# An unread 256-column bf16 matmul in each step of a two-layer recurrence

## The chip, the cores and the metric

The kernel runs on the 8 cores of one Trainium2 chip, each core with one sequence of the batch and no exchange between cores. The metric is the device time in microseconds of the slowest core.

## The reference, cut to what matters

Four blocks follow one another on an input of 8 x 512 x 128: a memory-filter block, six layers of local attention with feed-forward, a recurrent block, and a mixture of experts, each with a layer norm behind it. The change lies in the recurrent block, whose core is:

```python
def lru_layer(x, Wi, Wif, Whf, bhf, h0):
    ni = jnp.tanh(jnp.einsum('btd,hd->bth', x, Wi))
    fi = jnp.einsum('btd,hd->bth', x, Wif)
    def step(h, inp):
        ni_t, fi_t = inp
        g = jax.nn.sigmoid(h @ Whf.T + bhf + fi_t)
        h_next = h + g * (jnp.tanh(ni_t) - h)
        return (h_next, h_next)
    _, hs = jax.lax.scan(step, h_init, ...)
    return hs
for i in range(2):
    h = lru_layer(h, lWi[i], lWif[i], lWhf[i], lbhf[i], l_init_hidden[i])
```

Each of the 512 steps of a layer needs the one before it: a product of a 128-vector with a 128 x 128 matrix, a sigmoid and a blend.

## The kernel before, in words

Stages one and two (filter, attention layers) fill the first 640 us and are not touched. The third stage, `stage_recurrence`, holds the recurrent block and the experts. It has one instruction list for each engine, all written out over the same loop `for s in range(SEQ + LAG)` with SEQ = 512 and LAG = 21. In step s layer 0 (n = 0) works at time t = s and layer 1 (n = 1) at t = s - 21 (`cells(s)`), so from s = 21 to 511 both layers advance in one step.

One cell is three links that follow one another. TensorE (PE) adds the product of the state with the recurrent weights to a column of PSUM: `product` (L1318) does it as four fp32 matmuls of 32 weight columns with one moving column, each of which the trace shows as two weight loads and two matmuls, so eight records of each kind. ScalarE (ACT, L1550) takes a sigmoid of the column, and VectorE (DVE, L1810) makes the next state with a two-element scan, which raises `v_done[n]`. PE waits for it (`pe.wait_ge(v_done[n], t + 1)`) at the head of the next step. The columns of layer 0 lie in the PSUM tiles a0first and a0rest, those of layer 1 in chunks of CH = 16 steps in turn in a1even and a1odd, of which columns 0 to 15 are used here and 0 to 255 by some experts at the end.

Behind the two products PE has in its queue:

- in 4 steps of 16 (s % 16 = 0 to 3, "making" steps) one more call of `product` with 16 moving columns, which prepares the next chunk of layer 1 (bias, input, forget gate, hidden part);
- in the other 12 what `beside(s, early, late, mixed)` gives: one operation or none. `early` prepares the next 128 inputs (norms at L81, L94, L115, products at L1337 to L1349), `late` finishes 128 outputs and does router and shared expert (L1357 to L1394), and `mixed(0)` runs the eight experts on the first half (L1406 picks gates, L1412, L1419 and L1420, L1430).

Two-record fp32 matmuls of 128 weight columns, single-record matmuls in float32r (L1412, L1420) and bf16 matmuls (L1380, L1406, L1419) occur there. PE works its queue in order, so the next step's product stands behind all of these. After the loop, `end` does the last late part and the experts of the second half.

Of the kernel before, what the change touches and what calls it, by code (L numbers as in the profile page):

```python
# [33 lines left out]
def need(eng, sem, value):  # L34

    if value > 0:
        eng.wait_ge(sem, value)
# [1029 lines left out]
def stage_recurrence(nc, ins, keep):  # L1067
# [11 lines left out]
    CH = 16  # L1079
# [32 lines left out]
    HALF = SEQ // 2  # L1112
# [12 lines left out]
    with ExitStack() as ctx:  # L1125
# [72 lines left out]
        a1 = [f.ps("a1even", [P, BANK]), f.ps("a1odd", [P, BANK])]  # L1198
# [32 lines left out]
        def unit(src, u):  # L1231
            return src[:, u * P:(u + 1) * P]
# [4 lines left out]
        def cells(s):  # L1237

            return [(n, s - LAG * n) for n in range(2) if 0 <= s - LAG * n < SEQ]

        def making(s, at):

            r, k = divmod(s, CH)
            return r - 1 if r >= 1 and k == at and r <= NCH else None

        def column(n, t):

            if n == 0:
                return a0[0][:, t:t + 1] if t < P else a0[1][:, t - P:t - P + 1]
            return a1[t // CH % 2][:, t % CH:t % CH + 1]  # L1250

        def inputs0(u):

            return a0[0][:, 0:P] if u == 0 else a0[1][:, (u - 1) * P:u * P]

        def beside(s, early, late, mixed):

            if s not in TICK:
                return
            tick = TICK[s]  # L1260
            u, k = divmod(tick, EARLY)
            if u + 1 < UNITS:
                early(u + 1, k)
            for u, at in enumerate(LATE_AT):
                if 0 <= tick - at < LATE:
                    late(u, tick - at)
            if 0 <= tick - MIXED_AT < MIXED:
                mixed(0, tick - MIXED_AT)
# [45 lines left out]
        def _(pe):  # L1314
            def product(out, weights, src, start, stop):

                for m in range(0, P, COLS):
                    last = pe.matmul(out[m:m + COLS, :], weights[:, m:m + COLS], src, start=start, stop=stop, skip_group_check=True)  # L1318
                return last

            def early(u, k):
                if k == MEAN:
                    pe.wait_ge(summed_in, u + 1)
                    before.pe_mean(pe, 2 * u + 1, u + 1, total[:, :])
                if k == VAR:
                    before.pe_var(pe, 2 * u + 1)
                if k == SPREAD:
                    before.pe_spread(pe, 2 * u + 1)
                if k == RMS_VAR:
                    before.pe_var(pe, 2 * u + 2)  # L1330
                if k == RMS_SPREAD:
                    before.pe_spread(pe, 2 * u + 2)
                if k == CANDIDATE:

                    pe.wait_ge(xn_done, u + 1)
                    need(pe, tanh_done[0], 2 * u)
                    pe.matmul(bank[1], w[:, W_I[0], :], unit(xn, u), start=True, stop=True).then_inc(ni_in[0], 1)  # L1337
                if k == ROOT and u == 0:

                    pe.wait_ge(ready, 7)  # L1340
                    pe.matmul(inputs0(0), bias[:, 0, :], keep["ones"][:, :], start=True, stop=False, skip_group_check=True)
                if k == GAIN and u == 0:
                    pe.matmul(a0[1][:, 0:(UNITS - 1) * P].rearrange("p (k t) -> p k t", t=P), bias[:, 0, :],
                              keep["ones"][:, :].unsqueeze(1).broadcast_to([P, UNITS - 1, P]), start=True, stop=False, skip_group_check=True)
                if k == FORGET:
                    pe.matmul(inputs0(u), w[:, W_IF[0], :], unit(xn, u), start=False, stop=False, skip_group_check=True)
                if k == KEEP:
                    pe.wait_ge(tanh_done[0], 2 * (u + 1))
                    pe.matmul(inputs0(u), w[:, W_HF[0], :], unit(tn[:, 0, :], u), start=False, stop=True, skip_group_check=True).then_inc(a_in[0], 1)  # L1349
# [91 lines left out]
            pe.wait_ge(keep["lru_in"], 32)  # L1441
            for k in range(EARLY):
                early(0, k)
            for s in range(SEQ + LAG):
                for n, t in cells(s):

                    pe.wait_ge(v_done[n], t + 1)
                    product(column(n, t), w[:, W_HF[n], :], v[n][:, t:t + 1], False, True).then_inc(a_ps[n], 1)
                r = making(s, AT_BIAS)
                if r is not None:  # L1450
                    product(a1[r % 2][:, 0:CH], bias[:, 1, :], keep["ones"][:, 0:CH], True, False)
                r = making(s, AT_INPUT)
                if r is not None:

                    pe.wait_ge(h_made, r + 1)
                    steps = slice(r * CH, (r + 1) * CH)
                    product(ni1[:, steps], w[:, W_I[1], :], h0[:, steps], True, True).then_inc(ni_in[1], 1)
                r = making(s, AT_FORGET)
                if r is not None:
                    product(a1[r % 2][:, 0:CH], w[:, W_IF[1], :], h0[:, r * CH:(r + 1) * CH], False, False)  # L1460
                r = making(s, AT_HIDDEN)
                if r is not None:

                    pe.wait_ge(tanh_done[1], 2 * (r + 1))
                    product(a1[r % 2][:, 0:CH], w[:, W_HF[1], :], tn[:, 1, r * CH:(r + 1) * CH], False, True).then_inc(a_in[1], 1)
                beside(s, early, late, mixed)
# [482 lines left out]
```

## Time and profile before

| | |
|---|---|
| time before, median of 3 runs | 1143.42 us (1143.19 to 1144.41) |
| span of the profiled execution, slowest core (6) | 1141.9 us |
| spans of the other cores | 1136.2 to 1141.0 us |
| first product of the recurrence on core 6 | at 657.7 us |
| stretch in which both layers advance | 674.4 to some 1085 us |

The span runs from the first to the last instruction of a core; the runs' time is 1.5 us longer than this execution's span. Times in rows are microseconds unless marked ns, and always of core 6 unless the row says otherwise. PEclk is the clock granted to TensorE, 1.00 for 2.4 GHz and 0.50 for 1.2 GHz. A matmul record's end is modelled and holds the time through the array, so records overlap.

### The profile page before, as it was taken

The page shows a single profiled execution, that of the slowest core. Times are in us where ns is not written, and L with a number is a line of the kernel's source. Part 1 is how long each engine was busy: PE and PEld are TensorE (multiplying, and loading weights), DVE is VectorE, ACT ScalarE, POOL GpSimd, SP SyncE. Part 2 cuts the span into 40 slices and gives each one's busy share as a digit, 9 for nine tenths or more (in the row PEclk, how much of TensorE's full clock was granted, in tenths as well). Part 3 has the DMA queues.
Part 4 walks back from the last instruction along what each step waited for, and adds up shares of the span by engine and source line. Part 5 has one row for each costly group of instructions (what it writes and reads, how often), then busy time and mean ns, then how long its engine had stood idle before and what let it go on. Part 6 is the DMA issues. An engine that isn't in the chain of part 4 may idle for free. (4 is left out here: it accounts for less than half of the span.)

```text
span 1141.9 us, 37421 instructions; the slowest of 8 cores (1136.2 to 1141.9 us)
## 1 busy us (share of the span) xinstructions
PE 932.2 (82%) x14858; PEld 739.2 (65%) x14858; DVE 710.5 (62%) x2660; ACT 658.1 (58%) x2513; POOL 443.6 (39%) x378
## 2 busy tenths in 40 slices
PE   7489999999999999999998667556656768886755
PEld 3368788788878878878887545445544546665534
DVE  6687888888878788787773233433434444444435
ACT  0257887888868888887887224333334344443323
POOL 0487777677667776766762100400000000000002
PEclk9569999999989999998999655555555555555557
DMA  3212102102112110210000200000000000000000
GB/s 101 65 22 68 50 11 80 50 11 72 25 39 55 32 50 11 80 50 10 11 11 10 81 2 3 3 3 3 3 3 3 3 3 3 3 3 7 3 1 5
DMA packets 16109, 30.06 MB, mean 26 GB/s; under 512 B 4008, under 2 KB 7360, under 8 KB 15936
## 3 DMA queue, kind: packets, MB, share of 16 engines
q1 hardware_dynamic: 15936, 27.68, 8.9%
q8 instruction: 118, 1.93, 0.7%
q14 instruction: 55, 0.45, 0.1%
HBM read 21.12 MB, written 0.26 MB: 19 GB/s over the span
## 5 line engine op out<-in xcount | busy, mean ns | idle before, releaser
L1810 DVE TENSOR_TENSOR_SCAN sb_rec_state<-sb_rec_factor,sb_rec_state 128x2 f32<-128x2 f32 x1024 | 150.7, 172 | 254.8 <-ACT sb_rec_factor L1550 253.9
L1318 PE MATMUL ps_rec_a0rest<-sb_rec_state,sb_keep_lru_w 128*32 128x1 f32 x3072 | 109.8, 202 | 91.1 <-DVE sb_rec_state L1810 90.9
L679 ACT ACTIVATE sb_lay_prob<-ps_lay_bankS,sb_lay_nmax,sb_lay_rn 128x128 f32<-128x128 f32 x384 | 171.8, 467 | 4.8 <-DVE sb_lay_nmax L937 4.4
L1550 ACT ACTIVATE sb_rec_factor<-ps_rec_a0rest 128x1 f32<-128x1 f32 x384 | 66.2, 172 | 185.7 <-PE ps_rec_a0rest L1318 185.3
L1318 PEld LDWEIGHTS ps_rec_a0rest<-sb_rec_state,sb_keep_lru_w 128*32 128x32 f32 x3072 | 77.1, 140 | 140.2 <-DVE sb_rec_state L1810 127.8
L785 POOL TENSOR_TENSOR sb_lay_rn<-sb_lay_floor,sb_keep_power 128x8 f32<-128x8 f32 x96 | 158.2, 1648 | 6.1 <-DVE sb_lay_floor L917 3.8
L438 PE MATMUL ps_lay_bankA<-sb_lay_wqkv,sb_lay_xs 128*128 128x512 f32 x432 | 144.1, 444 | 18.0 <-DVE sb_lay_rotb L885 10.4
L793 POOL TENSOR_TENSOR sb_lay_rot<-sb_lay_rot,sb_lay_rotb 128x512 f32<-128x512 f32 x96 | 123.6, 1288 | 23.8 <-DVE sb_lay_rotb L885 23.8
L505 PE MATMUL ps_lay_bankS<-sb_lay_kT,sb_lay_qT 64*128 64x128 f32 x768 | 113.7, 289 | 0.0
L505 PEld LDWEIGHTS ps_lay_bankS<-sb_lay_kT,sb_lay_qT 64*128 64x128 f32 x768 | 95.0, 191 | 26.7 <-issue 26.7
L642 ACT ACTIVATE sb_lay_sq<-ps_lay_bankA 128x512 f32<-128x512 f32 x96 | 58.2, 607 | 67.2 <-PE ps_lay_bankA L438 66.9
L384 POOL TENSOR_TENSOR sb_lay_prob<-sb_lay_prob,sb_lay_rsum 128x512 f32<-128x512 f32 x48 | 50.5, 1052 | 119.3 <-DVE sb_lay_rsum L945 119.3
L438 PEld LDWEIGHTS ps_lay_bankA<-sb_lay_wqkv,sb_lay_xs 128*128 128x128 f32 x432 | 74.5, 200 | 32.1 <-DVE sb_lay_rotb L885 14.1
L103 POOL TENSOR_TENSOR sb_rec_behind_rstd<-sb_rec_behind_var,sb_keep_power 128x1 f32<-128x1 f32 x4 | 2.2, 547 | 227.2 <-DVE sb_rec_behind_var L99 227.2
L679 ACT ACTIVATION_READ_ACCUMULATOR sb_lay_prob<-ps_lay_bankS,sb_lay_nmax,sb_lay_rn 128x1 f32 x384 | 81.6, 212 | 0.0
L926 DVE TENSOR_REDUCE sb_lay_smax<-ps_lay_bankS 128x4 f32<-128x512 f32 x96 | 65.3, 680 | 18.8 <-PE ps_lay_bankS L514 15.7
L1318 PE MATMUL ps_rec_a1odd<-sb_rec_state,sb_keep_lru_w 128*32 128x1 f32 x2048 | 69.4, 195 | 8.7 <-DVE sb_rec_state L1810 8.7
L1596 POOL TENSOR_TENSOR sb_rec_acc<-sb_rec_acc,sb_rec_term 128x256 f32<-128x256 f32 x16 | 12.3, 769 | 153.3 <-DVE sb_rec_term L1770 153.3
L885 DVE TENSOR_TENSOR sb_lay_rotb<-ps_lay_bankA,sb_lay_tab 128x256 f32<-128x256 f32 x192 | 71.6, 415 | 0.0
L1318 PE MATMUL ps_rec_a1even<-sb_rec_state,sb_keep_lru_w 128*32 128x1 f32 x2048 | 68.8, 194 | 3.5 <-DVE sb_rec_state L1810 3.4
L1318 PE MATMUL ps_rec_a0first<-sb_rec_state,sb_keep_lru_w 128*32 128x1 f32 x1024 | 36.6, 202 | 41.0 <-DVE sb_rec_state L1810 40.5
L879 DVE TENSOR_TENSOR sb_lay_rot<-ps_lay_bankA,sb_lay_tab 128x512 f32<-128x512 f32 x96 | 65.6, 683 | 3.1 <-ACT sb_lay_sq L642 3.1
(271 smaller groups left out, 2238.8 us busy)
## 6 DMA issues: line engine op xcount, KB each, us to landing
sb_keep_wraw<-att_wqkv SPq DMA_DIRECT2D x36, 256.0 KB, 6.3
sb_lay_vmix<-sb_lay_vtok SPq DMA_DIRECT2D x48, 128.0 KB, 2.3
sb_lay_wo<-att_wo SPq DMA_DIRECT2D x6, 512.0 KB, 3.9
sb_lay_w<-ffn_w SPq DMA_DIRECT2D x6, 384.0 KB, 4.3
sb_rec_we<-moe_w SPq DMA_DIRECT2D x3, 512.0 KB
sb_lay_w<-ffn_w SPq DMA_DIRECT2D x6, 192.0 KB, 4.1
sb_lay_scale<-att_scale SPq DMA_DIRECT2D x6, 128.0 KB, 5.7
sb_keep_lru_w<-lru_w SPq DMA_DIRECT2D x1, 576.0 KB, 7.5
```

The lines of the kernel that those rows point to most:

```text
L438: last = pe.matmul(bank[:, :], xs[a][:, i % 2, :], wqkv[c][:, j, :], start=(n == 0), stop=(n == 2))
L505: last = pe.matmul(bank[:, k * P:(k + 1) * P], qT[rows, pair, :], kT[rows, pair, i % 2, :], start=False, stop=k == HQ - 1 and u == 0, skip ...
L642: act.activation(sq[:, j % 2, :], bankA[j % 2][:, :], ACT.Square).then_inc(sq_done, 1)
L679: last = act.activation(prob[:, place, :], bankS[q % 2][:, k * P:(k + 1) * P], ACT.Exp, bias=nmax[:, place:place + 1], scale=rn[:, i % 2, ...
L785: pool.tensor_tensor(rn[:, i % 2, j, :], floor[:, i % 2, j, :], keep["power"][:, 0:1].broadcast_to([P, HB]), ALU.pow).then_inc(rn_done, 1)
L793: pool.tensor_tensor(rot[:, i % 2, j, :], rot[:, i % 2, j, :], rotb[:, j % 2, :], ALU.add).then_inc(added, 1)
L879: dve.tensor_tensor(rot[:, i % 2, j, :].rearrange("p (h e) -> p h e", e=DH), part, cos, ALU.mult).then_inc(rot_cos, 1)
L885: last = dve.tensor_tensor(rotb[:, j % 2, :].rearrange("p (h e) -> p h e", e=DH)[:, :, a:a + H2], part[:, :, c:c + H2], sin, ALU.mult)
L926: dve.tensor_reduce(smax[:, heads], bankS[q % 2][:, :].rearrange("p (h e) -> p h e", e=P), AX.X, ALU.max, negate=True).then_inc(smax_done, 1)
L1318: last = pe.matmul(out[m:m + COLS, :], weights[:, m:m + COLS], src, start=start, stop=stop, skip_group_check=True)
L1550: act.activation(factor[n][:, 1, t:t + 1], column(n, t), ACT.Sigmoid, scale=-1.0).then_inc(kept[n], 1)
L1810: dve.tensor_tensor_scan(state[n][:, BEFORE:TO, t + 1], factor[n][:, :, t], state[n][:, V:TO + 1, t], 0.0, ALU.mult, ALU.add).then_inc(v_d ...
```

## The change

PE gets 448 more matmuls, one behind layer 1's product in each step whose t % 16 is at least 2, and two more ahead of the loop. Each has the 128 x 128 bf16 identity as weights and 256 columns of the bf16 attention mask as moving data; it writes columns 256 to 511 of that a1 tile which layer 1 is not using in this chunk. No instruction waits for it, it waits for none, and nobody reads what it writes. The two ahead of the loop start the sums there. No other engine's list changes.

```diff
+            for k in range(2):
+                pe.matmul(a1[k][:, HALF:2 * HALF], keep["ident16"][:, :], keep["mask"][:, 1, 0:HALF], start=True, stop=True,
+                          skip_group_check=True)
             for s in range(SEQ + LAG):
                 for n, t in cells(s):
 
                     pe.wait_ge(v_done[n], t + 1)
                     product(column(n, t), w[:, W_HF[n], :], v[n][:, t:t + 1], False, True).then_inc(a_ps[n], 1)
+                    if n and t % CH >= 2:
+                        pe.matmul(a1[(t // CH + 1) % 2][:, HALF:2 * HALF], keep["ident16"][:, :], keep["mask"][:, 1, 0:HALF],
+                                  start=False, stop=True, skip_group_check=True)
                 r = making(s, AT_BIAS)
```

## Rows read from the trace of the kernel before

**Rows 1.** The page: share of engines, then the span in 40 slices.
```profile
PE 932.2 (82%) x14858; PEld 739.2 (65%) x14858; DVE 710.5 (62%) x2660; ACT 658.1 (58%) x2513; POOL 443.6 (39%) x378
...
PEclk9569999999989999998999655555555555555557
```

**Rows 2.** Chain that ended last, 780 to 810 us, by line.
```profile
by line: PE ps_rec_a0rest L1318 33.8%; ACT sb_rec_factor L1550 13.9%; DVE sb_rec_state L1810 13.4%; issue 6.9%; PE ps_rec_bank L1391 4.9%; PE ps_rec_bank L1387 4.8%; PE ps_rec_a1odd L1318 2.6%; PE ps_rec_a0first L1394 2.4%; PE ps_rec_bank L
```

**Rows 3.** Timeline of a plain step: start, length, engine, line, idle time before.
```profile
814.73 0.28 PE L1318 MATMUL ps_rec_a0rest<-sb_rec_state,sb_keep_lru_w 128*32 128x1 f32 x8 [0.38 <-DVE sb_rec_state L1810]
...
815.51 0.29 PE L1318 MATMUL ps_rec_a0rest<-sb_rec_state,sb_keep_lru_w 128*32 128x1 f32 x8 [0.38 <-DVE sb_rec_state L1810]
```

**Rows 4.** Timeline of a step with one bf16 matmul of 256 columns.
```profile
925.65 0.28 PE L1318 MATMUL ps_rec_a0rest<-sb_rec_state,sb_keep_lru_w 128*32 128x1 f32 x8 [0.37 <-DVE sb_rec_state L1810]
...
925.99 0.10 PEld L1406 LDWEIGHTS ps_rec_bank<-sb_rec_gates,sb_rec_pick 128*128 128x128 bf16 x1
925.99 0.40 PE L1406 MATMUL ps_rec_bank<-sb_rec_gates,sb_rec_pick 128*128 128x256 bf16 x1
...
926.42 0.14 PEld L1318 LDWEIGHTS ps_rec_a0rest<-sb_rec_state,sb_keep_lru_w 128*32 128x32 f32 x3 [0.33 <-DVE sb_rec_state L1810]
```

**Rows 5.** Timeline of PE: bf16 and float32r matmul in one step, then float32r alone.
```profile
944.43 0.28 PE L1318 MATMUL ps_rec_a0rest<-sb_rec_state,sb_keep_lru_w 128*32 128x1 f32 x8 [0.38 <-DVE sb_rec_state L1810]
...
944.76 0.40 PE L1419 MATMUL ps_rec_bank<-sb_rec_gates,sb_rec_b3pick 128*128 128x256 bf16 x1
944.80 0.56 PE L1420 MATMUL ps_rec_bank<-sb_rec_xpart,sb_rec_we2part 128*128 128x256 f32 x1
945.30 0.29 PE L1318 MATMUL ps_rec_a0rest<-sb_rec_state,sb_keep_lru_w 128*32 128x1 f32 x8
...
946.13 0.23 PE L1318 MATMUL ps_rec_a0rest<-sb_rec_state,sb_keep_lru_w 128*32 128x1 f32 x4
```

**Rows 6.** Timeline of PE: bf16 and fp32 matmul in one step, then fp32 alone.
```profile
953.34 0.29 PE L1318 MATMUL ps_rec_a0rest<-sb_rec_state,sb_keep_lru_w 128*32 128x1 f32 x8
...
954.42 0.29 PE L1318 MATMUL ps_rec_a0rest<-sb_rec_state,sb_keep_lru_w 128*32 128x1 f32 x8
...
955.47 0.23 PE L1318 MATMUL ps_rec_a0rest<-sb_rec_state,sb_keep_lru_w 128*32 128x1 f32 x4
```

**Rows 7.** Groups by line, 676 to 1085 us: records, busy time, mean ns.
```profile
L1412 PE MATMUL ps_rec_bank<-sb_rec_xpart,sb_rec_we0part 128*128 128x256 f32 x24 | 13.9, 579 | 0.0
L1420 PE MATMUL ps_rec_bank<-sb_rec_xpart,sb_rec_we2part 128*128 128x256 f32 x24 | 13.8, 573 | 0.0
L1430 PE MATMUL ps_rec_a0first<-sb_rec_hs,sb_rec_we 128*128 128x128 f32 x32 | 11.9, 475 | 0.0
...
L1419 PE MATMUL ps_rec_bank<-sb_rec_gates,sb_rec_b3pick 128*128 128x256 bf16 x8 | 3.2, 396 | 0.0
...
L94 PE MATMUL ps_rec_bank<-sb_keep_mean,sb_rec_behind_sq 128*128 128x1 f32 x6 | 1.8, 361 | 0.0
```

**Rows 8.** Timeline of PE in a making step, its last product included.
```profile
791.67 0.29 PE L1318 MATMUL ps_rec_a0rest<-sb_rec_state,sb_keep_lru_w 128*32 128x1 f32 x8 [0.38 <-DVE sb_rec_state L1810]
...
791.91 0.29 PE L1318 MATMUL ps_rec_a1odd<-sb_keep_ones,sb_rec_bias 128*32 128x16 f32 x8
...
792.45 0.28 PE L1318 MATMUL ps_rec_a0rest<-sb_rec_state,sb_keep_lru_w 128*32 128x1 f32 x8 [0.25 <-DVE sb_rec_state L1810]
```

**Rows 9.** Windows: stretch, busy time of PE, PEld, DVE, ACT, POOL, then PEclk.
```profile
800.00:850.00 50.00, 31.41 (x1147) 24.65 (x1141) 20.81 (x159) 19.47 (x138) 0.00 (x0) 0.50 0.01 3
940.00:1020.00 80.00, 68.84 (x1733) 51.04 (x1732) 38.53 (x219) 34.61 (x217) 4.47 (x6) 0.50 0.01 3
```

**Rows 10.** Groups by line, 250 to 300 us, where PEclk is 1.00.
```profile
L564 PE MATMUL ps_lay_bankW<-sb_keep_mean,sb_lay_ysq 128*128 128x1 f32 x6 | 1.1, 260 | 0.0
```

**Rows 11.** Timeline around the first product of the recurrence.
```profile
656.58 0.80 PE L1349 MATMUL ps_rec_a0first<-sb_rec_tn,sb_keep_lru_w 128*128 128x128 f32 x2 [0.28 <-ACT sb_rec_tn L1475]
...
657.70 0.29 PE L1318 MATMUL ps_rec_a0first<-sb_rec_state,sb_keep_lru_w 128*32 128x1 f32 x8 [0.32 <-DVE sb_rec_state L1614]
```

## The prediction, made before the change was run

> **What bounds the kernel now.** I read the page first: in the last 17 of 40 slices PEclk shows 5, save for a 7 in the very last, and all engines are less busy than before [rows 1]. That is the recurrence, and TensorE runs it at 1.2 GHz. Then the chain that ended last: in 780 to 810 us it goes round the products at L1318, the sigmoid at L1550 and the scan at L1810 (33.8, 13.9 and 13.4%), with full matmuls of the side work between (L1387, L1391, L1394) [rows 2]. So the time of this stage is a sum over steps, and a step has one of two lengths. In a plain step PE starts the product of layer 0 at 814.73 and the next at 815.51: 0.775 us, in which PE waited 0.38 us for the scan [rows 3]. There the loop of three engines bounds, and PE has spare time. In a step with a full fp32 matmul behind the products the next product starts 1.05 us after the last (954.42 to 955.47) and waits for no scan: there PE's queue bounds [rows 6]. The question is then how much of PE's time an added matmul takes in each kind of step, and whether the clock answers to it.
>
> **The change in a plain step.** The trace has the added instruction already, in form and place: L1406 is a bf16 load of 128 x 128 and one matmul of 256 columns, behind both products. Load and matmul start at 925.99, the matmul's record ends at 926.39 and the next product's load starts at 926.42, after 0.33 us of waiting for the scan [rows 4]. The step takes 0.77 us (925.65 to 926.42), as a plain one. So in the some 200 plain steps of the two-layer stretch the added matmul costs nothing; the wait for sigmoid and scan covers it. How near it comes: the float32r record from 944.80 to 945.36 was followed by a product at 945.30, so a product may start 0.06 ahead of the recorded end [rows 5]. Then the added matmul frees the array at +0.68 us of a step of 0.775, about 0.1 us early. Without that cover each nanosecond past it would be paid some 200 times. The 20 steps at the end in which layer 1 runs alone have only one product ahead, so more room: nothing.
>
> **In a step that PE's queue bounds.** Here the added matmul stands ahead of the side work. Its own array time: a bf16 record of 256 columns lasts 396 ns [rows 7], and 256 columns at 1.2 GHz are 0.213 us of it. But it need not cost 0.213: behind a float32r matmul alone the next product starts 0.83 us after the last (945.30 to 946.13), behind bf16 plus float32r 0.87 (944.43 to 945.30) [rows 5]. The bf16 matmul adds 0.03 to 0.04 there, as the long fp32 load of the next one goes on beneath it. With fp32 work it is the same: 1.08 us with the bf16 matmul (953.34 to 954.42), 1.05 without [rows 6]. I take 0.034 for each.
>
> How many: rows 7 give 48 float32r records, of which 8 stand with a bf16 one (L1419), so 40 steps. Pairs of fp32 records with full weights are 76: 16 of L1430 (32 records) and, counted by the same view, 60 of its other lines (18 of the shared expert, 42 of norms, inputs and outputs); 5 of the 16 stand with L1406, so 71. The condition t % 16 >= 2 keeps 14 of 16: 35 and 62 steps. Together 97 x 0.034 = 3.3 us.
>
> **Where a bf16 matmul already stands.** In 8 + 5 steps, some 11 with the condition, the load beneath which the matmul could hide is already hidden. The added one then pays its columns, 0.213 us: 11 x 0.213 = 2.3 us. Bounds: 0.10 if more overlaps (1.1 us), 0.24 if the load shows too (2.6 us). The 3 steps with L1406 alone go past their room of 0.1 by some 0.1: 0.3 us.
>
> **In making steps.** 120 of them have the added matmul ahead of a third product. Today the third product starts 0.24 into the step and its record lasts 0.29, with 0.25 us of wait before the next step's product [rows 8]. With the added matmul it starts at +0.68, and its eight records keep PE for 0.10 to 0.15 (0.29 less the some 0.2 that a one-column record of the products lasts). That ends at +0.78 to 0.83 against 0.775. So a step pays 0 to 0.05 us. No row has a column-sliced product behind a full matmul with a third to follow; the nearest is the product at 945.30 that follows one without loss [rows 5], so I take a value near the low end, 0.01: 1.2 us, between 0 and 6. What the making product delays is needed some 12 steps later, so nothing waits.
>
> **The rest.** The two matmuls ahead of the loop stand between L1349 and the first product: 0.80 us from 656.58, then the product at 657.70 [rows 11]. Two records of 0.396 set off by 0.21 end at some 657.94, less 0.06, so the product slips 0.2 us, once. The side work's results come 0.2 us later in their step; ACT and DVE take them one or more steps later, behind the next cell, so I count nothing. The added matmul writes a PSUM tile that ACT does not read in that chunk.
>
> **The clock.** The stretch 940 to 1020 us has a matmul of 256 columns and full weights, or more, in most of its steps (48 float32r, 16 fp32 pairs, 16 bf16 in 96 steps), and PE busy for 68.84 of 80 us; its granted clock is 0.50 [rows 7, 9]. A plain step with the added matmul becomes what those steps are now. So I forecast 1.2 GHz in the whole two-layer stretch. Only for 940 to 1020 with the added matmuls on top has the trace no like. The Trainium skill, page "TensorE: Matmul & The Clock Gate", section "Part 1: The HAM clock gate", says that the throttled state is the default and activity releases it. By that rule more matmuls might set the clock free, and the sum would be that of the second rival (1082 us) in place of 1150; rows 9 show a busier stretch than the plain one (31.41 of 50 us) that it did not set free.
>
> **Sum.** 3.3 + 2.3 + 0.3 + 1.2 + 0.2 = 7.3 us; some 9 of the loaded steps end in a longer wait for ACT or DVE that takes their part up (0.3 us and what hides behind it, say 0.8). That leaves 6.5. The profiled execution, 1141.9 us in span, becomes 1148.4; the runs' median lies 1.5 above it, 1143.4, and becomes 1149.9, 0.57% slower. Low bound: nothing in making steps and 0.10 at the doubled ones, 4.1 us, 1147.5. High bound: 0.05 in making steps and 0.24 at the doubled ones, 12 us, 1155.5.
>
> **Rivals.**
>
> *The clock opens throughout* (ends faster). The same form, fp32 with one column and full weights, lasts 361 ns at 1.2 GHz (L94) and 260 at 2.4 (L564), 0.72 of it [rows 7, 10]. From first load to the end of the product's last matmul are 0.29 us in each step; 0.72 of that saves 0.08 over 490 steps, 39 us. The loaded steps fall to the loop's length: the stretch of 410 us has 490 steps of 0.837, which is 30 us over 490 x 0.775, of which 8 are long waits; 22 us go. 1143.4 - 61 = 1082. It decides from the point at which the added matmuls raise the granted clock and hold it while each takes half its time. For it: PE's share rises in 448 steps. Against: 940 to 1020 [rows 9].
>
> *The clock opens only from 940 to 1020.* 96 steps of 0.70 and 3 us of waits are 70 in place of 84 us: 14 less, with 4 us of cost outside: some 1133. For it: nothing in the trace is as dense at 0.50 as this stretch would be. Against: at 2.4 GHz the matmuls fill less of a step.
>
> *Nothing is paid.* The queue's loads overlap even more than here and making steps have room: 1143.4 to 1145. For: rows 4. Against: rows 5 and 6 show a price in 13 steps.
>
> *The whole matmul is paid wherever PE bounds.* No overlap: 108 steps x 0.24 = 26 us, 120 making steps x 0.05 = 6: 1175. Against: rows 5.
>
> **How the numbers follow.** My forecast, 1147.5 to 1155.5, gets 0.72; nothing paid 0.13; clock open throughout 0.05, in part 0.06; the whole matmul 0.04. 1149.9 is the likeliest. A range from 1142 to 1156 leaves out both clock cases and the last rival, 0.15. About 0.2% (2.3 us) is what a measurement of this kernel can tell from no change. Faster by more: 0.11. Within: 0.13 and a low edge of my own case, 0.14. Slower: 0.75.
>
> **What the profile after would show.** PEclk 5 in slices 24 to 38; a step with nothing but the added matmul of 0.77 to 0.78 us; L1412 steps of 0.87 in place of 0.83; fp32 steps of 1.08; L1419 steps of 1.08 in place of 0.87; making steps of at most 0.79. What would make me wrong: a granted clock of 1.00 anywhere in 675 to 1085 us; plain steps over 0.78; making steps of 0.82 and more, which would put the time near 1155.

## The result, and the profile after

The changed kernel takes 1148.26 us, the median of 6 runs (1146.83 to 1150.14); the kernel before, run beside it on the same chip, 1143.31 us (6 runs, 1140.87 to 1144.41). The ratio is 1.0045, with a 95% interval of 1.0035 to 1.0055: slower by 0.35 to 0.55%, some 5 us. In some executions, of the kernel before too, the cores of one die (cores 0 to 3, or 4 to 7) show a lower granted clock and take longer (the kernel before took 1209.01 and 1222.80 us in 2 of 17 runs beside experiments one to four), and the ratios leave these out. The forecast was 1149.9. The profiled execution after has a span of 1145.0 us on its slowest core, core 0, against 1141.9 before; the eight cores lie between 1141.7 and 1145.0.

The page after, the engines' shares and the row of the granted clock, to be held against [rows 1]:

```profile
PE 1024.9 (90%) x15238; PEld 779.2 (68%) x15308; DVE 710.4 (62%) x2660; ACT 658.9 (58%) x2513; POOL 443.2 (39%) x378
...
PEclk9589999999989999989999555555555555555557
```

PE is busy 93 us longer, and the clock's row shows 5 in all of slices 24 to 39. (Slice 23 is 6 before and 5 after; the last one is 7 in both.) The groups of the added matmul in the two-layer stretch, 674 to 1088 us (shape, records, busy us and mean ns of one, then idle time ahead of them):

```profile
L1453 PE MATMUL ps_rec_a1odd<-sb_keep_mask,sb_keep_ident 128*128 128x256 bf16 x219 | 86.7, 396 | 0.0
L1453 PE MATMUL ps_rec_a1even<-sb_keep_mask,sb_keep_ident 128*128 128x256 bf16 x210 | 83.2, 396 | 0.0
```

So 429 records of the added matmul have 396 ns each, 170 us by the record, and the kernel is some 5 us longer. Two windows, with the columns of [rows 9]:

```profile
800.00:850.00 50.00, 45.43 (x1202) 29.51 (x1202) 20.98 (x157) 19.78 (x138) 0.00 (x0) 0.50 0.02 4
940.00:1020.00 80.00, 77.14 (x1714) 54.98 (x1712) 37.13 (x210) 32.97 (x206) 4.44 (x6) 0.50 0.01 3
```

PE went from 31.41 to 45.43 of 50 us and from 68.84 to 77.14 of 80 us, both still at a granted clock of 0.50. The chain that ended last, 780 to 810 us, by line:

```profile
by line: PE ps_rec_a0rest L1318 27.6%; PE ps_rec_a1even L1453 12.0%; PE ps_rec_a1odd L1453 8.8%; DVE sb_rec_state L1816 8.1%; ACT sb_rec_factor L1556 7.9%; PE ps_rec_a1odd L1318 6.4%; PE ps_rec_a1even L1318 6.2%; issue 4.2%; PE ps_rec_bank 
```

Against [rows 2] the share of L1318 writing a0rest fell from 33.8 to 27.6%, that of the sigmoid from 13.9 to 7.9 and that of the scan from 13.4 to 8.1. L1453 has 20.8%. The chain now passes through the added matmul, although it costs next to nothing there: in a plain step two ways of nearly the same length run side by side, and the chain shows one of them. A share in the chain is not a price.

The steps themselves, on PE (start, length, line). A plain step, then one with the making product:

```profile
815.76 0.40 PE L1453 MATMUL ps_rec_a1odd<-sb_keep_mask,sb_keep_ident 128*128 128x256 bf16 x1
816.21 0.28 PE L1318 MATMUL ps_rec_a0rest<-sb_rec_state,sb_keep_lru_w 128*32 128x1 f32 x8
...
816.98 0.28 PE L1318 MATMUL ps_rec_a0rest<-sb_rec_state,sb_keep_lru_w 128*32 128x1 f32 x8
...
817.30 0.40 PE L1453 MATMUL ps_rec_a1odd<-sb_keep_mask,sb_keep_ident 128*128 128x256 bf16 x1
817.63 0.31 PE L1318 MATMUL ps_rec_a1odd<-sb_keep_ones,sb_rec_bias 128*32 128x16 f32 x8
817.76 0.28 PE L1318 MATMUL ps_rec_a0rest<-sb_rec_state,sb_keep_lru_w 128*32 128x1 f32 x8
```

From product to product 0.77 us (816.21 to 816.98), as in [rows 3]; the added matmul's record ends at 816.16 and the next product starts at 816.21. In the making step the third product starts 0.65 into the step and the next step's product 0.78 after the last, while the third product's record has still 0.18 us to run.

A step with the added matmul, a bf16 and a float32r one, then a step with the added one and float32r:

```profile
943.57 0.28 PE L1318 MATMUL ps_rec_a0rest<-sb_rec_state,sb_keep_lru_w 128*32 128x1 f32 x8
...
943.90 0.40 PE L1453 MATMUL ps_rec_a1odd<-sb_keep_mask,sb_keep_ident 128*128 128x256 bf16 x1
944.09 0.42 PE L1419 MATMUL ps_rec_bank<-sb_rec_gates,sb_rec_b3pick 128*128 128x256 bf16 x1
944.16 0.56 PE L1420 MATMUL ps_rec_bank<-sb_rec_xpart,sb_rec_we2part 128*128 128x256 f32 x1
944.65 0.29 PE L1318 MATMUL ps_rec_a0rest<-sb_rec_state,sb_keep_lru_w 128*32 128x1 f32 x8
...
944.98 0.40 PE L1453 MATMUL ps_rec_a1odd<-sb_keep_mask,sb_keep_ident 128*128 128x256 bf16 x1
...
945.52 0.29 PE L1318 MATMUL ps_rec_a0rest<-sb_rec_state,sb_keep_lru_w 128*32 128x1 f32 x8
```

1.08 us (0.87 before) and 0.87 us (0.83 before) [rows 5]. And a pair of fp32 records:

```profile
954.12 0.29 PE L1318 MATMUL ps_rec_a0rest<-sb_rec_state,sb_keep_lru_w 128*32 128x1 f32 x8
...
954.64 0.64 PE L1430 MATMUL ps_rec_a0first<-sb_rec_hs,sb_rec_we 128*128 128x128 f32 x2
955.21 0.29 PE L1318 MATMUL ps_rec_a0rest<-sb_rec_state,sb_keep_lru_w 128*32 128x1 f32 x8
```

1.09 us against 1.05 [rows 6]; the median of all such steps is 1.08. In all steps of one kind together, with the interval from one layer-0 product to the next taken in both traces (slowest core of each), step by step:

| kind of step | steps | change of one | sum |
|---|---|---|---|
| plain, with the added matmul | 195 | +2 ns (775 ns in both, by the median) | 0.5 us |
| making | 120 | +4 ns | 0.5 us |
| float32r alone | 28 | +31 ns | 0.9 us |
| fp32 pair | 59 | +29 to 30 ns | 1.7 to 1.8 us |
| bf16 beside float32r or fp32 | 10 | +214 ns | 2.1 us |
| L1406 or another light one alone | 5 | +36 ns | 0.2 us |
| a long wait in the step | 11 | | -0.2 us |
| without the added matmul | 62 | | -0.1 |

They sum to some 5.6 us. The first and the last layer-0 product of the loop are 426.75 us apart before (657.70 to 1084.45) and 432.36 after (655.04 to 1087.40): 5.6 again, which the runs' medians give as 5.0.

### The profile page after: what moved, and what is told of

It reads as the page before. It is cut to its first block and busy times, and to the rows that moved or that the text cites. A ratio compares the mean times of both kernels' runs of the same rounds, so it can differ in the third digit from the quotient of the medians.

```text
span 1145.0 us, 38251 instructions; the slowest of 8 cores (1141.7 to 1145.0 us)
## 1 busy us (share of the span) xinstructions
PE 1024.9 (90%) x15238; PEld 779.2 (68%) x15308; DVE 710.4 (62%) x2660; ACT 658.9 (58%) x2513; POOL 443.2 (39%) x378
## 5 line engine op out<-in xcount | busy, mean ns | idle before, releaser
L1318 PEld LDWEIGHTS ps_rec_a0rest<-sb_rec_state,sb_keep_lru_w 128*32 128x32 f32 x3072 | 77.2, 140 | 90.0 <-DVE sb_rec_state L1816 76.1
L1318 PE MATMUL ps_rec_a0rest<-sb_rec_state,sb_keep_lru_w 128*32 128x1 f32 x3072 | 109.2, 201 | 20.1 <-DVE sb_rec_state L1816 12.9
L1453 PE MATMUL ps_rec_a1odd<-sb_keep_mask,sb_keep_ident 128*128 128x256 bf16 x224 | 88.7, 396 | 0.0
L1453 PE MATMUL ps_rec_a1even<-sb_keep_mask,sb_keep_ident 128*128 128x256 bf16 x224 | 88.7, 396 | 0.0
L1318 PE MATMUL ps_rec_a1odd<-sb_rec_state,sb_keep_lru_w 128*32 128x1 f32 x2048 | 69.4, 195 | 4.1 <-DVE sb_rec_state L1816 4.0
L1318 PE MATMUL ps_rec_a1even<-sb_rec_state,sb_keep_lru_w 128*32 128x1 f32 x2048 | 68.7, 193 | 1.0 <-DVE sb_rec_state L1816 1.0
```

The source lines that it names most:

```text
L1453: pe.matmul(a1[(t // CH + 1) % 2][:, HALF:2 * HALF], keep["ident16"][:, :], keep["mask"][:, 1, 0:HALF], start=False, stop=True, skip_group ...
```

## The experiments

Theory 1 is that of the forecast: the clock stays at 1.2 GHz, the added matmul hides in the plain steps, and costs its part of PE's queue in the loaded ones, little where a long weight load can go on beneath it. The rivals were a price spread over plain steps, a price of the whole matmul wherever PE bounds, and a clock that the added work opens. The result of every added matmul stays unread, so no kernel here computes less than the one before, or anything else.

**One: the added matmul left out of the steps with side work.** SIDE is the list of those steps, by number.

```
-                    if n and t % CH >= 2:
+                    if n and t % CH >= 2 and s not in SIDE:
```

> The added matmul stays in plain and making steps and is left out of the steps in which PE has other side work behind its products (a fixed list of some 135 steps). Theory (the price is paid where PE's queue bounds, and the wait for sigmoid and scan covers the rest): 1143.3 to 1144.5 us, no measurable change against before; steps with a float32r matmul back at 0.83 us, fp32 pairs at 1.05, doubled ones at 0.87. Rival (the added matmuls cost everywhere a little, by PE's instruction stream or by PSUM writes): two thirds of the added matmuls are still there, so some 3 of the 5 us stay, 1146.5 us.

Measured: 1142.59 us beside 1143.30, ratio 0.9994 (0.9985 to 1.0003). The whole slowdown is gone, with the added matmul still in the plain and making steps. Loaded steps are back at their length, here two with float32r and no added matmul, 0.84 us apart (core 4):

```profile
950.81 0.29 PE L1318 MATMUL ps_rec_a0rest<-sb_rec_state,sb_keep_lru_w 128*32 128x1 f32 x8
...
951.14 0.58 PE L1412 MATMUL ps_rec_bank<-sb_rec_xpart,sb_rec_we0part 128*128 128x256 f32 x1
951.65 0.29 PE L1318 MATMUL ps_rec_a0rest<-sb_rec_state,sb_keep_lru_w 128*32 128x1 f32 x8
```

Plain steps are 2 to 4 ns and making steps 2 to 9 ns longer than before, 1.2 us at most and within what the ratio can tell. The price stands in the steps with side work.

**Two: the same matmul behind the side work of its step.** As many matmuls in the same steps; only the place in PE's queue differs.

```
-                    if n and t % CH >= 2:
-                        pe.matmul(a1[(t // CH + 1) % 2][:, HALF:2 * HALF], keep["ident16"][:, :], keep["mask"][:, 1, 0:HALF],
-                                  start=False, stop=True, skip_group_check=True)
...
                 beside(s, early, late, mixed)
+                t = s - LAG
+                if 0 <= t < SEQ and t % CH >= 2:
+                    pe.matmul(a1[(t // CH + 1) % 2][:, HALF:2 * HALF], keep["ident16"][:, :], keep["mask"][:, 1, 0:HALF],
+                              start=False, stop=True, skip_group_check=True)
```

> The same number of added matmuls, each behind the step's side work and making product instead of ahead of them. Theory (ahead, the matmul costs only 0.03 us because the long fp32 weight load of the side work runs beneath it): behind, no such load is left to cover, and each step with a float32r matmul or an fp32 pair pays the 256 columns, 0.21 us less the room: 0.83 becomes 1.04, 1.05 becomes 1.26. 28 + 62 steps at 0.2 instead of 0.03 give 15 to 17 us more than with the matmul ahead, 1163 to 1166 us; doubled steps stay at 1.08. Rival (a bf16 matmul of 256 columns simply takes little array time): the place does not matter, 1148 us.

Measured: 1166.31 us, ratio 1.0201 (1.0182 to 1.0219). A float32r step now (core 5):

```profile
961.55 0.29 PE L1318 MATMUL ps_rec_a0rest<-sb_rec_state,sb_keep_lru_w 128*32 128x1 f32 x8
...
961.87 0.58 PE L1412 MATMUL ps_rec_bank<-sb_rec_xpart,sb_rec_we0part 128*128 128x256 f32 x1
...
962.26 0.44 PE L1472 MATMUL ps_rec_a1even<-sb_keep_mask,sb_keep_ident 128*128 128x256 bf16 x1
962.62 0.20 PEld L1318 LDWEIGHTS ps_rec_a0rest<-sb_rec_state,sb_keep_lru_w 128*32 128x32 f32 x8 [0.22 <-issue]
962.62 0.29 PE L1318 MATMUL ps_rec_a0rest<-sb_rec_state,sb_keep_lru_w 128*32 128x1 f32 x8
```

1.07 us, where the changed kernel has 0.87 and the kernel before 0.83. By kind, against before: float32r +240 ns, fp32 pairs +217, doubled ones +230, making +4 to 20, plain +2; 23.7 us in all. (The doubled steps were expected to stay at 1.08; by the median they took 1.11.) So 0.03 us is not what such a matmul takes of PE; it is what is left when the load of the float32r or fp32 weights goes on beneath it. The changed kernel's trace shows that load: it starts with the added matmul, whose record runs from 944.98 to 945.38.

```profile
944.98 0.31 PEld L1420 LDWEIGHTS ps_rec_bank<-sb_rec_xpart,sb_rec_we2part 128*128 128x128 f32 x1
```

Behind the side work, the matmul has only the next product behind it. That product's load starts at 962.62, although both scans of its step had ended by 962.38, so it did not go on beneath the matmul, and the full 0.213 us of columns and a little more are paid. What holds that load back is not shown. The Trainium skill ("TensorE: Matmul & The Clock Gate", section "Step-by-step: what each phase is for") says that TensorE draws weight loads ahead of matmuls in flight, so that the next tile's weights load while this one runs. The changed kernel's float32r load at 944.98 agrees; the product's load at 962.62 was not drawn ahead.

**Three: two added matmuls in each step instead of one.**

```
                     if n and t % CH >= 2:
-                        pe.matmul(a1[(t // CH + 1) % 2][:, HALF:2 * HALF], keep["ident16"][:, :], keep["mask"][:, 1, 0:HALF],
-                                  start=False, stop=True, skip_group_check=True)
+                        for _ in range(2):
+                            pe.matmul(a1[(t // CH + 1) % 2][:, HALF:2 * HALF], keep["ident16"][:, :], keep["mask"][:, 1, 0:HALF],
+                                      start=False, stop=True, skip_group_check=True)
```

> Two added matmuls of 256 columns in each of the 448 places instead of one. Theory (a plain step has 0.1 us of room left behind one matmul, a making step almost none, and a step bound by PE pays the columns in full; the clock stays at 1.2 GHz): plain steps of 0.775 become 0.88 to 0.90, making steps 0.95 to 0.99, all loaded ones 0.21 longer: 22 + 24 + 23 = 69 us more than with one, 1215 us (1205 to 1225). Rival (the clock answers to denser work): a granted clock of 1.00 in part of 675 to 1085 us, and a time well below 1200 us.

Measured: 1210.86 us, ratio 1.0595 (1.0581 to 1.0610). A plain step and two windows (core 6):

```profile
850.26 0.29 PE L1318 MATMUL ps_rec_a0rest<-sb_rec_state,sb_keep_lru_w 128*32 128x1 f32 x8
...
851.13 0.29 PE L1318 MATMUL ps_rec_a0rest<-sb_rec_state,sb_keep_lru_w 128*32 128x1 f32 x8
```

```profile
675.00:1100.00 425.00, 406.77 (x8780) 249.27 (x8778) 156.49 (x1050) 142.76 (x983) 20.65 (x32) 0.50 0.01 3
980.00:1080.00 100.00, 98.40 (x1931) 66.70 (x1930) 38.60 (x224) 34.60 (x220) 4.37 (x6) 0.50 0.01 3
```

The plain step is 0.87 in place of 0.775, so the cover of a plain step holds one matmul and not two. Making steps grew by 0.20, float32r steps and fp32 pairs by 0.26, doubled ones by 0.43 against before. Beside the kernel with one matmul, the second costs 0.20 us in a making step and, by the median, its 0.213 in each kind of loaded step. And the clock stayed at 0.50 over the whole stretch, with PE recorded busy for 98.40 of 100 us.

**Four: three unread matmuls in a step, two in one with side work, and more ahead of the loop.** The mechanism of the rival with the open clock, put to the test with enough work.

```
+            def fill(count, tile=0, start=False):
+                for _ in range(count):
+                    pe.matmul(a1[tile][:, HALF:2 * HALF], keep["ident16"][:, :], keep["mask"][:, 1, 0:HALF], start=start,
+                              stop=True, skip_group_check=True)
...
+            ahead = {MEAN: 3, VAR: 1, ROOT: 3, SPREAD: 3, RMS_VAR: 5, RMS_SPREAD: 1, CANDIDATE: 1, FORGET: 1, KEEP: 3}
             for k in range(EARLY):
                 early(0, k)
+                fill(ahead.get(k, 0))
+            STALL = {87: 8, 89: 8, 367: 5, 381: 5, 394: 5, 407: 5, 415: 5, 429: 5, 444: 4, 455: 6, 462: 6}
...
-                    if n and t % CH >= 2:
-                        pe.matmul(a1[(t // CH + 1) % 2][:, HALF:2 * HALF], keep["ident16"][:, :], keep["mask"][:, 1, 0:HALF],
-                                  start=False, stop=True, skip_group_check=True)
+                t = max(s - LAG, 0)
+                fill(6 if s < 8 else STALL.get(s, 2 if s in SIDE else 3), (t // CH + 1) % 2)
```

> Unread matmuls of 256 columns fill PE's gaps: between the operations ahead of the loop (21 of them), six in each of the first 8 steps, then three in a plain or making step, two in a step with side work, four to eight in eleven steps in which PE has long waits. Nothing else changes. Theory of a free clock (dense work ahead of the loop sets the clock to 2.4 GHz and three matmuls in a step, 0.32 us at that clock, hold it): granted clock 1.00 in most of 650 to 1090 us, plain steps of 0.70 us, side-work steps of 0.72 to 0.80, 1090 to 1120 us. Rival (nothing of this kind holds it): the clock is 0.50 in the loop, three matmuls at 0.213 us make a plain step of 1.10 us, and the kernel takes 1280 to 1300 us. Between: the clock opens and falls again at a long wait, after which steps are of the second kind.

Measured: 1232.81 us, the median of 4 runs that lie between 1114.03 and 1238.33, so no interval is given. The cores of one execution tell why: core 0 took 1110.6 us at a mean clock of 0.952, core 1 took 1221.5 at 0.826. Cores 2, 6 and 7 are like core 1 (1236.6, 1213.9 and 1226.5 us), the others like core 0. In two other runs cores 1, 3, 4 and 5, then 3 and 6, took 1221 us and more, so the long cores are not those of one die; in the run of 1114.03 us no core took more than 1112.2. In the profiled execution the clock went to 1.00 at 647 to 659 us on all eight cores and stood there until 725 to 730. Then core 1 (windows with the columns of [rows 9]):

```profile
660.00:718.00 58.00, 57.53 (x1547) 39.42 (x1543) 24.24 (x175) 23.25 (x163) 7.67 (x19) 1.00 0.02 4
718.00:728.00 10.00, 7.12 (x166) 5.14 (x166) 6.46 (x18) 2.63 (x18) 7.15 (x6) 1.00 0.01 3
728.00:748.00 20.00, 20.00 (x379) 11.22 (x376) 5.02 (x38) 5.41 (x40) 0.00 (x0) 0.50 0.01 2
```

```profile
721.96 0.24 PE L1318 MATMUL ps_rec_a0first<-sb_rec_state,sb_keep_lru_w 128*32 128x1 f32 x8 [1.14 <-DVE sb_rec_state L1830]
...
725.38 0.24 PE L1318 MATMUL ps_rec_a0first<-sb_rec_state,sb_keep_lru_w 128*32 128x1 f32 x8 [1.14 <-DVE sb_rec_state L1830]
...
726.17 0.24 PE L1318 MATMUL ps_rec_a0first<-sb_rec_state,sb_keep_lru_w 128*32 128x1 f32 x8
...
728.71 0.29 PE L1318 MATMUL ps_rec_a0first<-sb_rec_state,sb_keep_lru_w 128*32 128x1 f32 x8
...
729.79 0.29 PE L1318 MATMUL ps_rec_a0first<-sb_rec_state,sb_keep_lru_w 128*32 128x1 f32 x8
```

Two steps in which PE waits 1.14 us for a scan, ahead of 721.96 and of 725.38, and soon after the granted clock is 0.50. From there a plain step is 1.08 us long (728.71 to 729.79), for three matmuls at 1.2 GHz do not fit in 0.775, and it is paid for over 300 us: PE is recorded busy for 20.00 of 20 us and the clock does not come back. All eight cores fell to 0.50 at 725 to 730 us. Four got the clock back only at 1049 to 1119 us; the other four had it back after 3 to 7 us. What decides between them is not shown. The two ends, 1110 and 1237 us, are one kernel on cores of one chip. At 1.00 the same loop is faster than any so far, the slow steps too: 0.79 us for an fp32 pair with two unread matmuls (725.38 to 726.17), against 1.05 with none at 0.50 [rows 6].

**Five: the long waits filled as well.** As four, with more matmuls in the steps where PE waits long.

```
-            STALL = {87: 8, 89: 8, 367: 5, 381: 5, 394: 5, 407: 5, 415: 5, 429: 5, 444: 4, 455: 6, 462: 6}
+            STALL = {85: 7, 86: 6, 87: 16, 88: 6, 89: 14, 90: 7, 91: 7, 92: 7, 93: 6, 367: 5, 381: 8, 394: 8, 407: 8, 415: 6, 429: 8,
+                     442: 6, 444: 5, 455: 10, 456: 6, 457: 6, 462: 6}
```

> As the dense fill before, with more unread matmuls where PE waits long: 85 to 89 (7, 6, 16, 6, 14), 90 to 93 (7, 7, 7, 6), and 8 to 10 in the long waits of the experts' steps. In the dense fill four cores kept 2.4 GHz and ended at 1110 to 1112 us; the other four had lost it at 726 to 730 us, in the two steps of 2.4 and 2.1 us at 87 and 89, ran plain steps of some 0.99 us from there, and ended at 1214 to 1237. Theory (the clock is lost where PE has nothing to do in those steps, and work put there holds it or wins it back): all cores at a clock of 0.95 and 1108 to 1115 us, 2.5 to 3% faster than before. Rival (it is chance at which point a core loses the clock): some cores over 1200 us again, and the time with them.

Measured: 1117.74 us, the median of 6 runs (1116.40 to 1131.59), beside 1143.12; ratio 0.9795 (0.9759 to 0.9830). That is 3 us above the range expected. By the median this is the fastest kernel here, ahead of the kernels before and after the change; one of the four runs of experiment four, at 1114.03 us, was shorter still. The cores of the profiled execution lie between 1108.6 and 1114.6 us; in the longest of the six runs two cores took 1129.0 and 1129.8 us at mean clocks of 0.936 and 0.937, so the hold is not firm on every core each time (no trace of that run is kept). The slowest, core 7:

```profile
735.00:940.00 205.00, 204.69 (x5790) 137.00 (x5784) 86.43 (x662) 83.09 (x607) 1.10 (x2) 1.00 0.02 4
```

```profile
725.56 1.92 PE L1444 MATMUL ps_rec_a1odd<-sb_keep_mask,sb_keep_ident 128*128 128x256 bf16 x16
727.54 0.24 PE L1318 MATMUL ps_rec_a0first<-sb_rec_state,sb_keep_lru_w 128*32 128x1 f32 x8
```

```profile
800.85 0.24 PE L1318 MATMUL ps_rec_a0rest<-sb_rec_state,sb_keep_lru_w 128*32 128x1 f32 x8
...
801.11 0.50 PE L1444 MATMUL ps_rec_a1odd<-sb_keep_mask,sb_keep_ident 128*128 128x256 bf16 x3
...
801.58 0.16 PEld L1318 LDWEIGHTS ps_rec_a0rest<-sb_rec_state,sb_keep_lru_w 128*32 128x32 f32 x8 [0.26 <-DVE sb_rec_state L1831]
801.58 0.24 PE L1318 MATMUL ps_rec_a0rest<-sb_rec_state,sb_keep_lru_w 128*32 128x1 f32 x8
```

The long step has 1.92 us of unread matmuls where the kernel before has PE wait, and the next product comes right behind them. On this core the clock stood at 1.00 from 657 to 1077 us, beyond the end of the loop. On all eight it held over 725 to 730 us, where experiment four had lost it on all eight; two cores lost it once for 3.4 us, at 946 and 949 us. That is what speaks for the two waits as the cause. One reservation stands: experiments one to four ran on one chip and five to seven on another, and four's kernel was not run on the second (the kernel before takes 1143.30 and 1143.12 us on the two).

A plain step is 0.73 us, and the scan still ends it: the load of the next product waits for the scan up to 801.58, and by the median of all plain steps 0.05 us pass from the scan's end to the product, as in the kernel before. Experiment six has a step of 0.73 us at this clock too, with no unread matmul in it (layer 0 works alone there, which at half clock takes as long as both layers, 0.77 us). So in a plain step the three unread matmuls cost nothing. From the first to the last layer-0 product are 401.30 us (657.00 to 1058.30), 25.45 less than before: the whole gain of 25.4 us.

**Six: the clock opened as in four, then the one matmul of the changed kernel.** This was to separate "one matmul doesn't open the clock" from "one matmul doesn't hold it".

```
+                t = max(s - LAG, 0)
+                if s < 8 or t % CH >= 2:
+                    fill(6 if s < 8 else 1, (t // CH + 1) % 2)
```

> Fill ahead of the loop and six unread matmuls in each of the first 8 steps, as in the dense fill, then exactly the one matmul per step of the changed kernel. It parts two readings of why the changed kernel stays at 1.2 GHz. Theory 1 (one matmul of 256 columns is not enough to hold the clock either): it is 1.00 up to some 665 to 675 us, falls to 0.50 within the steps before layer 1 begins or soon after, and the time is that of the changed kernel and some 2 us, 1148 to 1153. Theory 2 (one would hold it if only something had opened it): granted clock 1.00 on past 700 us and 1100 to 1125 us.

Measured: 1150.30 us, ratio 1.0056 (1.0041 to 1.0070). Core 0:

```profile
655.00:664.00 9.00, 8.52 (x133) 6.21 (x132) 1.90 (x12) 1.91 (x11) 0.00 (x0) 1.00 0.01 2
...
690.00:1085.00 395.00, 365.27 (x9014) 246.53 (x9014) 171.35 (x1146) 155.37 (x1053) 22.03 (x34) 0.50 0.01 4
```

The clock was open from 654.4 to 664.6 us, and the one matmul a step begins only at 674.69:

```profile
663.46 0.24 PE L1318 MATMUL ps_rec_a0first<-sb_rec_state,sb_keep_lru_w 128*32 128x1 f32 x8 [0.18 <-DVE sb_rec_state L1831]
...
664.92 0.29 PE L1318 MATMUL ps_rec_a0first<-sb_rec_state,sb_keep_lru_w 128*32 128x1 f32 x8 [0.49 <-DVE sb_rec_state L1831]
...
674.69 0.40 PE L1444 MATMUL ps_rec_a1odd<-sb_keep_mask,sb_keep_ident 128*128 128x256 bf16 x1
```

The six a step end with step 7, and the condition t % 16 >= 2 first holds at step 23, so steps 8 to 22 have no unread matmul at all. The clock shut among them, on all eight cores, 6 to 10 us before the first lone matmul. So no core ever had one matmul a step at an open clock: the time is as Theory 1 said, but the two readings are not parted. What is shown is that the one matmul a step did not open the clock again in the 410 us behind. That it would not hold an open clock is argued from experiment seven, where two a step did not. The steps before the clock shut are of use all the same: two of them, from 663.46 to 664.92, take 1.46 us, 0.73 each, with nothing in them but layer 0's product.

**Seven: five with two a step in place of three.**

```
-                fill(6 if s < 8 else STALL.get(s, 2 if s in SIDE else 3), (t // CH + 1) % 2)
+                fill(6 if s < 8 else STALL.get(s, 2), (t // CH + 1) % 2)
```

> As the fill with filled waits, but two unread matmuls in every step instead of three in plain and making ones. Theory (the clock is held by a dense enough PE, and two matmuls at 2.4 GHz are 0.21 us of a step of 0.73): the clock falls soon after the first steps and the time is near that with two matmuls in each place, 1205 to 1225 us. Rival (two suffice, the third only costs): 1105 to 1112 us, making steps of 0.73 instead of 0.77.

Measured: 1215.33 us, ratio 1.0632 (1.0618 to 1.0645). Core 0:

```profile
653.00:666.00 13.00, 12.14 (x194) 8.12 (x192) 3.43 (x21) 2.97 (x17) 0.55 (x1) 1.00 0.01 3
667.00:737.00 70.00, 70.00 (x1435) 42.82 (x1435) 24.10 (x166) 22.67 (x155) 9.91 (x21) 0.50 0.01 3
738.00:751.00 13.00, 12.83 (x268) 9.65 (x266) 4.01 (x27) 3.68 (x25) 3.39 (x3) 1.00 0.01 3
752.00:1041.00 289.00, 288.76 (x6054) 169.52 (x6051) 100.63 (x717) 95.06 (x662) 3.28 (x5) 0.50 0.01 3
```

Open behind the filled stretch at the start, shut behind it, open again behind the filled waits of steps 85 to 93, shut again for 289 us; all eight cores went that way, and shut at 662 to 672 and at 751 to 757 us with two matmuls in each step. Two in each plain step, here, give the price of experiment three and none of the gain of five.

## Why the prediction was right, point by point

- *The clock stays at 1.2 GHz.* It held: 5 in slices 24 to 39, 0.50 in both windows. Experiment three shows that twice the added matmuls leave it there too. The forecast rested on one row, the 940 to 1020 window, and said that nothing as dense as that stretch with the added work was in the trace; 77.14 of 80 us busy did not open it.
- *Plain steps cost nothing.* It held: 0.775 in both by the median (+2 ns each in the mean, 0.5 us in all), and experiment one, which keeps the added matmul in plain steps, has a ratio of 0.9994. "About 0.1 us early" is borne out by experiment three, where 0.213 us more lengthened the step by 0.092, so 0.12 us were free.
- *0.034 in a loaded step.* It held, at 0.030: 87 such steps were found with 2.6 us in place of 97 with 3.3 us. The reason given (the load goes on beneath the matmul) was only argued from two rows. Experiment two shows that the place decides, 0.22 to 0.24 behind the side work, and the load at 944.98 lies beneath the added matmul.
- *0.213 where a bf16 matmul already stands.* It held, at 0.214 in 10 steps: 2.1 us for 2.3.
- *L1406 alone, 0.3 us.* 0.2 measured: two such steps grew by 0.09 to 0.11 us each, as forecast for three.
- *Making steps, 1.2 us, between 0 and 6.* The term that was most over-sized: 120 steps grew by 4 ns each, 0.5 us on one pair of cores and 0.3 on another. The forecast had the third product, started at +0.68, hold PE up for 0.10 to 0.15 us. The trace shows it at 817.63, +0.65, and the next product of layer 0 at 817.76, 0.13 later, with 0.18 us of the third product's record to go. So the third product did take its 0.10 to 0.15, and it was the start that came 0.03 early, and the price was at the bottom of its bounds.
- *The two ahead of the loop, 0.2 us.* Mis-sized: from L1349 to the first product are 1.15 us (653.89 to 655.04) against 1.12 before [rows 11], 0.03 more. The product waits there for VectorE to make the first state, and the two records lie in that wait: they end 1.23 us after L1349 starts, where the forecast had 1.36.
- *0.8 us given back in long waits.* 0.2 was measured. This error goes against the two above, so part of the closeness of 1149.9 is luck: of 7.3 less 0.8 us forecast, 5.6 were found in the trace and 5.0 in the medians.

Of the rivals, the one with the whole matmul paid came out (1175 forecast) as what experiment two measures when the place is changed, at 1166. The rival with the clock open throughout was no idle thought: the mechanism exists, with three matmuls in a plain step, and is worth 25 us. Its price of 61 us was too high: the stretch from load to the product's last matmul was to shrink from 0.29 to 0.21 and shrank to 0.24, with a plain step of 0.73 and not 0.70. The unread matmuls are not what keeps that step at 0.73, as experiment six has it without them.

## What to carry to other kernels

Ask of an added matmul what follows it in the queue: ahead of a long weight load it cost 0.03 us, behind the same work 0.24, and in a step that waits for another engine nothing until the wait is full. A stretch at half clock that waits on other engines can be worth filling with unread matmuls, but a little of it only costs: one a step cost 0.5%, two 6%, three with the long waits filled gained 2%, and a filling that left two long waits open cost some cores 8%. Here it paid only when the long waits were filled too, and the granted clock of every core showed whether it held.

## What was not expected of the hardware

- PE recorded as busy does not mean that the clock opens: 70.00 of 70 us at 0.50 in experiment seven (667 to 737 us), 98.40 of 100 in three, 20.00 of 20 in four. The Trainium skill ("TensorE: Matmul & The Clock Gate", section "What's actually happening") says that the throttled state is the default and that activity releases it; five agrees, at 1.00 with dense unread matmuls, but the profile's busy share was no measure of it here.
- The clock that all eight cores lost at 725 to 730 us in experiment four came back on four of them after 3 to 7 us and on the other four only after some 320 to 390 us, with the same three matmuls a step. Which cores took long changed from execution to execution; why was not found.
- Between the two levels: in experiment six cores 0 and 1 were granted 0.81 for some microseconds at the end (core 0 from 1134.4 to 1139.1 us). What makes it was not looked into; it touches 5 to 7 us of one kernel and none of the comparisons.
